# Another order at the head of the routing stage: weight splits, the first gate and up chunk, and when batches 2 and 3 are normalised

## Chip, core and metric

One core of a Trainium2 chip runs the whole program: a grouped convolution, an attention layer with sparse queries, and a mixture of experts with a shared expert. The metric is the device time of one execution in microseconds, as the median of several runs; lower is better. One execution was also recorded by the hardware profiler, and all rows below come from that one.

## What is computed

The part of the reference that matters here is the feed-forward layer. `x` is the layer-normalised input of 16384 tokens of 256 channels.

```python
gu = x @ shared_gate_up_w                       # 256 -> 2*512
shared = _silu(gu[:, :Is]) * gu[:, Is:] @ shared_down_w
shared = shared * jax.nn.sigmoid(x @ shared_gate_w)
logits = x @ gate_w                             # 16 experts
probs = jax.nn.softmax(logits.astype(jnp.float32), axis=-1)
w, idx = jax.lax.top_k(probs, TOP_K)            # 8 of 16
...
slot = jnp.minimum(pos, CAPACITY)               # 128 slots per expert, first come first served
...
return (y + shared).reshape(B, S, H)
```

## The kernel before

The program has four stages: `front_program` (convolution), `attention_program`, `routing_program` and `shared_program`. The change touches `routing_program` alone. It works on 16 batches of 1024 tokens. For each batch it loads the token rows (`load`, SP), takes mean and variance (`tile_statistics` and `statistics`, DVE), turns them into scale and shift (`layer_norm`, POOL), normalises eight tiles of 128 tokens (`normal_tiles`, ACT, line 2110), stores the normalised rows (`store`, SP), transposes them on PE (`turn`, line 2458, with `columns` on ACT copying each quarter out of PSUM, line 2118), computes the gate logits (`gate`, PE, line 2473), and chooses experts. Beside that it computes the shared expert for the first 512 tokens of each batch. Products are made in three passes of split operands: `x_hi` by ACT (`half_high`, line 2126), `x_lo` by DVE (`half_low`, line 2301). The weights are split once, `w_hi` and `down_hi` by ACT (lines 2186 and 2187), `w_lo` and `down_lo` by DVE (lines 2396 and 2398). `half_gate_up(b, g)` (PE, line 2513) makes a gate block and an up block of six matmuls each for chunk g of four; `half_gate` (ACT, line 2133) applies silu; `half_gated` and `half_act_low` (DVE, lines 2310 and 2315) and `half_act_high` (ACT, line 2139) follow; `half_down(b, a)` (PE, line 2527) makes two output tiles for each of a = 0, 1, and `half_rows(b, a)` (DVE, line 2326) adds them to rows that SP has loaded (`load_half`, line 1982). SP writes them back (`store_half`, line 1987).

The order is written out by hand. Each engine has a prologue and then a `body(b, k, s)` per batch, called here a pass; `drive` unrolls passes 0 to 3 and 10 to 15 and loops over the others. Each engine executes its own list strictly in order, and semaphores tie the lists together. SP's list is its DMA queue: in pass b it issues `load(b + 5)`, which waits until batch b + 3 is normalised because it overwrites that batch's buffer, then `store(b + 3)`, then the two routing stores, in pass 0 a load of 4096 KB of expert weights (line 2019), then `store_half(b)` and `load_half(b + 1)`.

In a usual pass ACT normalises batch b + 3, two tiles between the silu of one chunk and the next; PE turns batch b + 2; DVE takes the statistics of batch b + 4 and makes `x_lo` of batch b + 1. PE's two limits in the pass that the prediction uses are these waits:

```python
                    if m == 3 or m == 5 or m == 7:
                        before = (m - 3) // 2
                        pe.wait_ge(half_silu_ok, SHARED_CHUNKS * b + before + 1)
...
                if later(b) or a > 0:
                    pe.wait_ge(half_ok, HALF_TILES * b + 2 * a)
```

The first says that the up block of chunk 1 (m = 3) reuses a PSUM bank that silu of chunk 0 must have read; the second that `half_down(b, 1)` waits for `half_rows(b, 0)`.

In the prologue the first two batches are normalised and turned, the weights split, and batch 2 is normalised on ACT before pass 0.

Of the kernel before, what the change touches and what calls it, by code (L numbers as in the profile page):

```python
# [31 lines left out]
def later(b):  # L32
    return not isinstance(b, int) or b > 0
# [1732 lines left out]
def routing_program(nc, t2_rows, xn2_rows, route_tab, sg_tab, gate_w, shared_gate_w, expert_gu, expert_down,  # L1766
                    c_ident, c_later, c_slot, c_expert, shared_gu, shared_down, sw, er):

    with ExitStack() as ctx:
# [330 lines left out]
        def _(act):  # L2100
# [56 lines left out]
            def body(b, k, s):  # L2157
                exponents(b)
                if plus(b, 3):
                    normalise(b + 3, k + 1 + s, 1 - s)  # L2160
                for g in range(SHARED_CHUNKS):
                    half_gate(b, g)
                    if plus(b, 3):
                        normal_tiles(1 - s, 2 * g, 2 * g + 1)
                    half_act_high(b, g)
                    if plus(b, 3):
                        normal_tiles(1 - s, 2 * g + 1, 2 * g + 2)
                if plus(b, 2):
                    columns(b + 2, s, 0)
                    columns(b + 2, s, 1)  # L2170
                if plus(b, 1):
                    half_high(b + 1, 1 - s)
                if plus(b, 2):
                    columns(b + 2, s, 2)
                    columns(b + 2, s, 3)
                table(b)

            normalise(0, 0, 0)
            normal_tiles(0, 0, TILES)
            for j in range(4):  # L2180
                columns(0, 0, j)
            normalise(1, 0, 1)
            normal_tiles(1, 0, TILES)
            half_high(0, 0)
            act.wait_ge(shared_in, 32)
            act.activation(sw.w_hi[:, :, :], raw_gu, ACT.Copy).then_inc(hi_ok, 1)
            act.activation(sw.down_hi[:, :, :], raw_down, ACT.Copy).then_inc(hi_ok, 1)
            for j in range(4):
                columns(1, 1, j)
            normalise(2, 1, 0)  # L2190
            normal_tiles(0, 0, TILES)
# [22 lines left out]
        def _(dve):  # L2214
# [115 lines left out]
            def body(b, k, s):  # L2330
# [11 lines left out]
                half_act_low(b, 3)  # L2342
                if isinstance(b, int) and b == B - 1:
                    first_rows()
# [49 lines left out]
            half_low(0, 0)  # L2394
            dve.wait_ge(hi_ok, 1)
            dve.tensor_tensor(sw.w_lo[:, :, :], raw_gu, sw.w_hi[:, :, :].bitcast(F32), ALU.subtract).then_inc(split_ok, 1)
            dve.wait_ge(hi_ok, 2)
# [3 lines left out]
            all_statistics(3)  # L2401
# [47 lines left out]
        def _(pe):  # L2449
# [81 lines left out]
            def body(b, k, s):  # L2531
                pe.wait_ge(xl_ok, b + 1)
                half_gate_up(b, 0)
# [25 lines left out]
            gate(0, 0, 1)  # L2559
            for j in range(4):  # L2560
                turn(1, 1, j)
# [509 lines left out]
```

## Time and profile before

| what | value |
|---|---|
| median of 3 runs | 3493.83 us (3485.55 to 3504.91) |
| profiled execution, its own time | 3485.16 us |
| its span in the trace | 3483.4 us |
| PE busy | 2986.5 us, 86% of the span |
| DVE busy | 2139.9 us, 61% |
| ACT busy | 1669.7 us, 48% |
| POOL busy | 675.2 us, 19% |

"Busy" is a share of the whole span and so a mean over stages with different limits. The routing stage runs from about 2669 us to beyond 3074 us of the trace, and its head, which the change rewrites, is the first 70 us of it. Start times below are from the span's start. The granted clock of PE is a share of full speed: 1.00 is 2.4 GHz, 0.50 is 1.2 GHz.

### The profile page before, as it was taken

The numbers are of one execution on the slowest core, as the hardware profiler recorded it, in microseconds if no ns is written. First come the engines' busy times: TensorE is split into PE (matmuls) and PEld (weight loads), VectorE is DVE, ScalarE is ACT, GpSimd is POOL, SyncE is SP. The second block draws the span as 40 slices with busy tenths as digits, with TensorE's granted clock in tenths as the row PEclk, the third lists the DMA queues.
The fourth block names the chain that finished last, engine by engine and source line by source line (L and its number), as shares of the span: only waits on it lengthen the run. The fifth ranks groups of instructions, "written<-read, shape, count | busy, mean of one in ns | idle before, by whom it ended". The sixth has DMA issues, their size and how long they took to land. (4 is left out here: it accounts for less than half of the span.)

```text
span 3483.4 us, 67580 instructions
## 1 busy us (share of the span) xinstructions
PE 2986.5 (86%) x21008; PEld 2388.0 (69%) x21008; DVE 2139.9 (61%) x7608; ACT 1669.7 (48%) x3061; POOL 675.2 (19%) x632
## 2 busy tenths in 40 slices
PE   7995888889888898898888988889856999968999
PEld 3443677767667676676766767677645788857888
DVE  4653776576776766767757576676753676643443
ACT  2653654544545546455454454544523566523333
POOL 4882020220201202112022020220220100041000
PEclk9997998889999989999998888999977999989999
DMA  5984443232332323424323242332313644334433
GB/s 164 283 260 141 111 103 92 83 93 80 96 100 85 95 77 85 112 75 107 89 84 91 70 109 71 85 104 62 86 56 101 194 131 138 104 100 127 147 121 109
DMA packets 277043, 385.20 MB, mean 111 GB/s; under 512 B 42704, under 2 KB 213856, under 8 KB 272736
## 3 DMA queue, kind: packets, MB, share of 16 engines
q1 hardware_dynamic: 266336, 358.76, 35.8%
q0 software_dynamic: 10496, 24.13, 2.9%
q8 instruction: 71, 1.16, 0.1%
q14 instruction: 140, 1.15, 0.1%
HBM read 149.75 MB, written 96.67 MB: 71 GB/s over the span
## 5 line engine op out<-in xcount | busy, mean ns | idle before, releaser
L1253 DVE CUSTOM_DVE_ANT_0 a_gain<-a_ps_sc,a_gain 128x256 f32<-128x256 f32 x2048 | 769.4, 421 | 335.6 <-ACT a_gain L1043 211.3
L1543 PE MATMUL a_ps_sc<-a_k_st,a_q_st 128*128 128x256 f32 x4096 | 809.9, 331 | 142.7 <-DVE a_mx L1253 113.8
L1043 ACT ACTIVATE a_gain<-a_ps_sc 128x512 f32<-128x512 f32 x1024 | 593.7, 598 | 511.0 <-PE a_ps_sc L1543 407.9
L1543 PEld LDWEIGHTS a_ps_sc<-a_k_st,a_q_st 128*128 128x128 f32 x4096 | 618.5, 209 | 291.0 <-DVE a_mx L1253 185.4
L913 POOL DMA_INDIRECT a_xr<-xn_tok,a_pick_row x80 | 77.6, 970 | 1692.3 <-DVE a_pick_row L1296 1598.0
L426 PE MATMUL f_ps_conv<-f_pad,f_w_all 32*32 32x512 f32 x4608 | 211.3, 626 | 10.6 <-DMA f_bias_t<-conv_b 9.2
L1610 PEld LDWEIGHTS a_ps_w<-a_probT,a_v_tok 128*128 128x128 f32 x1536 | 206.9, 217 | 16.2 <-issue 15.5
L1610 PE MATMUL a_ps_w<-a_probT,a_v_tok 128*128 128x128 f32 (+1 forms) x1536 | 213.3, 302 | 0.5 <-ACT a_probT L1074 0.5
L1588 PE MATMUL a_ps_w<-a_kT,a_q_bd 128*128 128x512 f32 (+1 forms) x384 | 201.8, 659 | 10.3 <-DVE a_q_bd L1306 7.1
L931 POOL TENSOR_SCALAR a_hot<-a_iota,a_pick_f 128x256 fp32r<-128x256 f32 (+1 forms) x160 | 180.4, 1142 | 1.4
L1253 DVE DVE_READ_ACCUMULATOR2_ANT a_mx<- 128x1 f32 x2048 | 169.7, 83 | 0.0
L1058 ACT ACTIVATE a_prob<-a_ps_w,a_mneg 128x1024 f32<-128x1024 f32 (+1 forms) x80 | 89.1, 1114 | 145.0 <-DVE a_mneg L1319 145.0
L1314 DVE TENSOR_REDUCE a_rmax<-a_ps_w 128x1 f32<-128x1024 f32 (+1 forms) x80 | 97.7, 1222 | 97.8 <-PE a_ps_w L1588 97.7
L1635 PE MATMUL a_ps_w<-a_d_hi,a_hot 128*128 128x256 f32 x640 | 150.9, 290 | 1.0 <-issue 1.0
L426 PEld LDWEIGHTS f_ps_conv<-f_pad,f_w_all 32*32 32x32 f32 x4608 | 84.0, 105 | 82.0 <-issue 72.7
L1635 PE MATMUL a_ps_w<-a_d_lo,a_hot 128*128 128x256 f32 x512 | 132.0, 289 | 0.0
L2852 DVE TENSOR_TENSOR s_act_f<-s_silu,s_ps_gu 128x512 f32<-128x512 f32 x64 | 44.1, 688 | 140.7 <-ACT s_silu L2789 140.7
L1635 PEld LDWEIGHTS a_ps_w<-a_d_hi,a_hot 128*128 128x128 f32 x640 | 121.1, 199 | 2.9 <-issue 2.9
L1588 PEld LDWEIGHTS a_ps_w<-a_kT,a_q_bd 128*128 128x128 f32 (+1 forms) x384 | 64.0, 183 | 81.9 <-issue 69.0
L2513 PE MATMUL r_ps_g<-r_x_hi,s_w_hi 128*128 128x512 f32 x256 | 106.9, 418 | 8.7 <-ACT r_w_down L2133 8.4
L2925 PE MATMUL s_ps_gu<-s_xT_hi,s_w_hi 128*128 128x512 f32 x256 | 104.6, 409 | 1.4 <-DVE s_xT_lo L2843 1.4
L1449 PE MATMUL a_ps_w<-a_wv_hi,a_xT_hi 128*128 128x256 f32 x256 | 80.0, 312 | 28.0 <-DVE a_row_next L1236 28.0
(277 smaller groups left out, 6595.1 us busy)
## 6 DMA issues: line engine op xcount, KB each, us to landing
a_q_st<-a_q_hi SPq DMA_DIRECT2D x256, 128.0 KB
a_q_st<-a_q_lo SPq DMA_DIRECT2D x256, 128.0 KB
f_xin<-x SPq DMA_DIRECT2D x32, 512.0 KB, 8.3
f_xres<-x SPq DMA_DIRECT2D x64, 256.0 KB, 4.5
t_tok<-f_t_sb SPq DMA_DIRECT2D x16, 1024.0 KB, 7.8
xn_tok<-f_xn_sb SPq DMA_DIRECT2D x16, 1024.0 KB, 4.5
a_xn<-xn_tok SPq DMA_DIRECT2D x16, 1024.0 KB, 6.0
a_k_st<-a_ks_hi SPq DMA_DIRECT2D x512, 32.0 KB
```

Of the source, the lines that this page charges most:

```text
L426: ins = pe.matmul(ps_conv[32 * j:32 * j + 32, q, :], w_all[32 * q:32 * q + 32, h, tap, :], pad[32 * q:32 * q + 32, s, h, y:y + HH, WIDE * ...
L931: pool.tensor_scalar(hot[0:n, a % 2, c, :], iota[0:n, :], pick_f[0:n, c:c + 1], -2.0 * P * a, ALU.subtract, ALU.is_equal).then_inc(hot_ok, 1)
L1043: act.activation(gain[:, u % 2].rearrange("p a s -> p (a s)"), ps_sc[:, u % 2, 1, :], ACT.Relu).then_inc(s_gain, 1)
L1058: act.activation(prob[0:n, :], ps_w[0:n, 2:4, :].rearrange("p a f -> p (a f)"), ACT.Exp, bias=mneg[0:n, c:c + 1], scale=SCALE, accum_out=p ...
L1253: ins = dve.tensor_tensor_reduce(gain[:, u % 2, j, :], ps_sc[:, u % 2, 0, HALF * j:HALF * j + HALF], gain[:, u % 2, j, :], 1.0, NEG, ALU.a ...
L1314: dve.tensor_reduce(rmax[0:n, c:c + 1], ps_w[0:n, 2:4, :].rearrange("p a f -> p (a f)"), AX.X, ALU.max).then_inc(rmax_ok, 1)
L1543: ins = pe.matmul(ps_sc[:, u % 2, part, HALF * j:HALF * j + HALF], q_st[:, s, P * i:P * i + P], k_st[:, s, j, HALF * part:HALF * part + HA ...
L1588: ins = pe.matmul(ps_w[0:n, 2 + y, :], q_bd[:, j, 0:n], kT[:, m, tok(y)], start=(j == 0), stop=(j == len(halves) - 1))
L1610: ins = pe.matmul(ps_w[:, 0, j * P:j * P + n], v_tok[:, i, P * m:P * m + P], probT[:, i, 0:n], start=(i == 0), stop=(i == TILES - 1))
L1635: ins = pe.matmul(ps_w[:, a, C * i:C * i + C], hot[:, a % 2, c, P * i:P * i + P], part[:, c, :], start=(c == 0 and part is d_hi), stop=(n ...
L2513: ins = pe.matmul(ps_g[:, HALF_RING[m], :], w[:, h, cols], x[:, h, :], start=(i == 0), stop=(i == len(passes) - 1))
L2925: ins = pe.matmul(ps_gu[:, g % 2, u, :], w[:, h, cols], x[:, h, at], start=(i == 0), stop=(i == len(passes) - 1))
```

## The change

Four engines' lists are written in another order; every instruction of before is still there.

- ACT makes `w_hi` right after batch 0 is normalised, `x_hi` of batch 0 and `down_hi` right after batch 0's columns, and only then normalises batch 1. Batch 2 is no longer normalised in the prologue: its tiles stand between the silus of pass 0, where batch 3's stood. Batch 3 is normalised in one piece at the end of pass 0.
- DVE makes `w_lo` before `x_lo` of batch 0, and takes the statistics of batch 3 in pass 0, behind the last `half_act_low`.
- PE makes gate and up block of chunk 0 of batch 0 ahead of the turns of batch 1, and leaves them out of pass 0.

```diff
--- before.py
+++ after.py
@@ -2155,16 +2155,20 @@
                                ).then_inc(tab_ok, 1)
 
             def body(b, k, s):
+                opening = isinstance(b, int) and b == 0
+                slot_of = 0 if opening else 1 - s
                 exponents(b)
-                if plus(b, 3):
+                if opening:
+                    normalise(2, 1, 0)
+                elif plus(b, 3):
                     normalise(b + 3, k + 1 + s, 1 - s)
                 for g in range(SHARED_CHUNKS):
                     half_gate(b, g)
                     if plus(b, 3):
-                        normal_tiles(1 - s, 2 * g, 2 * g + 1)
+                        normal_tiles(slot_of, 2 * g, 2 * g + 1)
                     half_act_high(b, g)
                     if plus(b, 3):
-                        normal_tiles(1 - s, 2 * g + 1, 2 * g + 2)
+                        normal_tiles(slot_of, 2 * g + 1, 2 * g + 2)
                 if plus(b, 2):
                     columns(b + 2, s, 0)
                     columns(b + 2, s, 1)
@@ -2174,21 +2178,22 @@
                     columns(b + 2, s, 2)
                     columns(b + 2, s, 3)
                 table(b)
+                if opening:
+                    normalise(3, 1, 1)
+                    normal_tiles(1, 0, TILES)
 
             normalise(0, 0, 0)
             normal_tiles(0, 0, TILES)
+            act.wait_ge(shared_in, 32)
+            act.activation(sw.w_hi[:, :, :], raw_gu, ACT.Copy).then_inc(hi_ok, 1)
             for j in range(4):
                 columns(0, 0, j)
+            half_high(0, 0)
+            act.activation(sw.down_hi[:, :, :], raw_down, ACT.Copy).then_inc(hi_ok, 1)
             normalise(1, 0, 1)
             normal_tiles(1, 0, TILES)
-            half_high(0, 0)
-            act.wait_ge(shared_in, 32)
-            act.activation(sw.w_hi[:, :, :], raw_gu, ACT.Copy).then_inc(hi_ok, 1)
-            act.activation(sw.down_hi[:, :, :], raw_down, ACT.Copy).then_inc(hi_ok, 1)
             for j in range(4):
                 columns(1, 1, j)
-            normalise(2, 1, 0)
-            normal_tiles(0, 0, TILES)
             drive(body, act)
 
             def rows_turned(e):
@@ -2340,6 +2345,8 @@
                 count(b)
                 half_gated(b, 3)
                 half_act_low(b, 3)
+                if isinstance(b, int) and b == 0:
+                    all_statistics(3)
                 if isinstance(b, int) and b == B - 1:
                     first_rows()
                 if plus(b, 4):
@@ -2391,14 +2398,13 @@
             dve.wait_ge(const_in, 16 * N_CONST)
             dve.tensor_copy(later_t[:, :], later_f[:, :]).then_inc(later_ok, 1)
             all_statistics(1)
-            half_low(0, 0)
             dve.wait_ge(hi_ok, 1)
             dve.tensor_tensor(sw.w_lo[:, :, :], raw_gu, sw.w_hi[:, :, :].bitcast(F32), ALU.subtract).then_inc(split_ok, 1)
+            half_low(0, 0)
             dve.wait_ge(hi_ok, 2)
             dve.tensor_tensor(sw.down_lo[:, :, :], raw_down, sw.down_hi[:, :, :].bitcast(F32), ALU.subtract
                               ).then_inc(split_ok, 1)
             all_statistics(2)
-            all_statistics(3)
             drive(body, dve)
 
             all_wide = le[:, :].rearrange("p (e t) -> p e t", e=EXPERTS)
@@ -2529,8 +2535,9 @@
                 ins.then_inc(half_down_pe, 1)
 
             def body(b, k, s):
-                pe.wait_ge(xl_ok, b + 1)
-                half_gate_up(b, 0)
+                if later(b):
+                    pe.wait_ge(xl_ok, b + 1)
+                    half_gate_up(b, 0)
                 half_gate_up(b, 1)
                 if plus(b, 1):
                     gate(b + 1, 1 - s, 0)
@@ -2557,6 +2564,9 @@
             pe.wait_ge(gate_in, 32)
             gate(0, 0, 0)
             gate(0, 0, 1)
+            pe.wait_ge(xl_ok, 1)
+            pe.wait_ge(split_ok, 1)
+            half_gate_up(0, 0)
             for j in range(4):
                 turn(1, 1, j)
             pe.wait_ge(later_ok, 2)
```

How the lists move. ACT in the prologue, before, down to the first silu (line 2133; `r_w_down` is the buffer in which silu's result lies, `e_y` holds the raw shared weights):

```order
L2110 ACTIVATE r_xn<-r_t,r_l_shift,r_l_rstd 128x256 x8
L2118 ACTIVATE r_xT<-r_ps_t 128x512 x4
L2110 ACTIVATE r_xn<-r_t,r_l_shift,r_l_rstd 128x256 x8
L2126 ACTIVATE r_x_hi<-r_xT 128x1024
L2186 ACTIVATE s_w_hi<-e_y 128x2048
L2187 ACTIVATE s_down_hi<-e_y 128x1024
L2118 ACTIVATE r_xT<-r_ps_t 128x512 x4
L2110 ACTIVATE r_xn<-r_t,r_l_shift,r_l_rstd 128x256 x8
L2146 ACTIVATE r_sg_exp<-r_logits 128x8
L2148 ACTIVATE r_expo<-r_below_max 128x128
L2133 ACT_TABLE_LOAD
L2133 ACTIVATE r_w_down<-r_ps_g 128x512
```

The same stretch of ACT's list now:

```order
L2110 ACTIVATE r_xn<-r_t,r_l_shift,r_l_rstd 128x256 x8
L2188 ACTIVATE s_w_hi<-e_y 128x2048
L2118 ACTIVATE r_xT<-r_ps_t 128x512 x4
L2126 ACTIVATE r_x_hi<-r_xT 128x1024
L2192 ACTIVATE s_down_hi<-e_y 128x1024
L2110 ACTIVATE r_xn<-r_t,r_l_shift,r_l_rstd 128x256 x8
L2118 ACTIVATE r_xT<-r_ps_t 128x512 x4
L2146 ACTIVATE r_sg_exp<-r_logits 128x8
L2148 ACTIVATE r_expo<-r_below_max 128x128
L2133 ACT_TABLE_LOAD
L2133 ACTIVATE r_w_down<-r_ps_g 128x512
```

The split of the weights has moved ahead of batch 0's columns and of batch 1, and one run of eight `r_xn` tiles is gone from the way to the first silu.

ACT at the end of pass 0, before, from the first two columns of batch 2 (`r_xT`) to the exponentials of batch 1:

```order
L2118 ACTIVATE r_xT<-r_ps_t 128x512 x2
L2126 ACTIVATE r_x_hi<-r_xT 128x1024
L2118 ACTIVATE r_xT<-r_ps_t 128x512 x2
L2154 ACTIVATE r_tab<-r_ps_b 128x256
L2146 ACT_TABLE_LOAD
L2146 ACTIVATE r_sg_exp<-r_logits 128x8
L2148 ACTIVATE r_expo<-r_below_max 128x128
```

The same stretch of ACT's list now:

```order
L2118 ACTIVATE r_xT<-r_ps_t 128x512 x2
L2126 ACTIVATE r_x_hi<-r_xT 128x1024
L2118 ACTIVATE r_xT<-r_ps_t 128x512 x2
L2154 ACTIVATE r_tab<-r_ps_b 128x256
L2110 ACTIVATE r_xn<-r_t,r_l_shift,r_l_rstd 128x256 x8
L2146 ACT_TABLE_LOAD
L2146 ACTIVATE r_sg_exp<-r_logits 128x8
L2148 ACTIVATE r_expo<-r_below_max 128x128
```

Eight `r_xn` tiles, batch 3, now stand between the copy of the routing table (`r_tab`) and the next pass.

DVE at the end of pass 0, before, from the last `half_gated` (`r_w_down<-r_w_down,r_ps_g`) and `half_act_low` (`r_act_lo`) on:

```order
L2310 TENSOR_TENSOR r_w_down<-r_w_down,r_ps_g 128x512
L2315 TENSOR_TENSOR r_act_lo<-r_w_down,r_act_hi 128x512
L2222 BN_STATS r_l_stats<-r_t 128x6 x4
L2301 TENSOR_TENSOR r_x_lo<-r_xT,r_x_hi 128x1024
L2326 SCALAR_TENSOR_TENSOR r_w_down<-r_ps_g,r_sg,r_w_down 128x256 x2
L2222 BN_STATS r_l_stats<-r_t 128x6 x4
```

The same stretch of DVE's list now:

```order
L2315 TENSOR_TENSOR r_w_down<-r_w_down,r_ps_g 128x512
L2320 TENSOR_TENSOR r_act_lo<-r_w_down,r_act_hi 128x512
L2227 BN_STATS r_l_stats<-r_t 128x6 x8
L2233 BN_AGGR r_l_mv<-r_l_stats 128x2 x8
L2237 TENSOR_SCALAR r_l_var<-r_l_mv 128x8
L2238 TENSOR_SCALAR r_l_neg<-r_l_mv 128x8
L2227 BN_STATS r_l_stats<-r_t 128x6 x4
L2306 TENSOR_TENSOR r_x_lo<-r_xT,r_x_hi 128x1024
L2331 SCALAR_TENSOR_TENSOR r_w_down<-r_ps_g,r_sg,r_w_down 128x256 x2
```

The statistics of batch 3 (eight tiles, then aggregates) now stand ahead of those of batch 4 and of `x_lo` of batch 1.

## Rows read from the trace of the kernel before

**Rows 1.** Stretches: length; busy PE, PEld, DVE, ACT, POOL; clock; DMA share; GB/s.

```profile
2684.00:2704.40 20.40, 18.64 (x82) 16.16 (x82) 12.49 (x43) 12.50 (x20) 2.76 (x3) 0.63 0.67 206
2711.70:2723.00 11.30, 11.26 (x34) 9.20 (x35) 5.71 (x35) 4.77 (x9) 0.00 (x0) 0.50 0.57 189
2739.50:2762.70 23.20, 23.20 (x157) 20.38 (x156) 16.48 (x68) 14.86 (x26) 2.13 (x3) 1.00 0.94 314
```

**Rows 2.** Timeline of PE, the head: start, duration, line, tiles, [idle before <-releaser].

```profile
2688.87 6.98 PE L2473 MATMUL r_ps_b<-r_w_gate,r_xT 128*128 128x18 f32 x32 [0.78 <-ACT r_xT L2118]
...
2699.89 0.47 PE L2513 MATMUL r_ps_g<-r_x_hi,s_w_hi 128*128 128x512 f32 x1 [0.38 <-issue]
...
2711.74 0.79 PE L2513 MATMUL r_ps_g<-r_x_hi,s_w_hi 128*128 128x512 f32 x1 [7.42 <-ACT r_w_down L2133]
```

**Rows 3.** Timeline of ACT, the head (columns as in Rows 2).

```profile
2694.43 1.90 ACT L2186 ACTIVATE s_w_hi<-e_y 128x2048 fp32r<-128x2048 f32 x1
...
2698.96 1.18 ACT L2118 ACTIVATE r_xT<-r_ps_t 128x512 f32<-128x512 f32 x2 [0.69 <-PE r_ps_t L2458]
2705.44 4.04 ACT L2110 ACTIVATE r_xn<-r_t,r_l_shift,r_l_rstd 128x256 f32<-128x256 f32 x8 [5.30 <-POOL r_l_shift L2044]
2709.38 0.20 ACT L2146 ACTIVATE r_sg_exp<-r_logits 128x8 f32<-128x8 f32 x1
...
2711.09 0.60 ACT L2133 ACTIVATE r_w_down<-r_ps_g 128x512 f32<-128x512 f32 x1
```

**Rows 4.** Timeline of ACT, second pass (batch 1).

```profile
2739.49 0.60 ACT L2133 ACTIVATE r_w_down<-r_ps_g 128x512 f32<-128x512 f32 x1
...
2750.95 0.59 ACT L2110 ACTIVATE r_xn<-r_t,r_l_shift,r_l_rstd 128x256 f32<-128x256 f32 x1
...
2756.55 0.39 ACT L2154 ACTIVATE r_tab<-r_ps_b 128x256 f32<-128x256 f32 x1
...
2762.72 0.60 ACT L2133 ACTIVATE r_w_down<-r_ps_g 128x512 f32<-128x512 f32 x1
```

**Rows 5.** Timeline of PE, second pass.

```profile
2749.44 1.03 PE L2458 MATMUL r_ps_t<-r_ident,r_xn 128*128 128x128 f32 x8
...
2756.17 0.39 PE L2527 MATMUL r_ps_g<-s_down_hi,r_act_hi 128*128 128x256 f32 x1
```

**Rows 6.** Timeline of DVE, head and second pass.

```profile
2703.39 2.71 DVE L2222 BATCH_NORM_STATS2 r_l_stats<-r_t 128x6 f32<-128x256 f32 x8
...
2751.68 1.40 DVE L2222 BATCH_NORM_STATS2 r_l_stats<-r_t 128x6 f32<-128x256 f32 x4
2753.48 1.23 DVE L2301 TENSOR_TENSOR r_x_lo<-r_xT,r_x_hi 128x1024 fp32r<-128x1024 f32 x1 [0.40 <-ACT r_x_hi L2126]
2755.24 0.88 DVE L2326 SCALAR_TENSOR_TENSOR r_w_down<-r_ps_g,r_sg,r_w_down 128x256 f32<-128x256 f32 x2 [0.53 <-PE r_ps_g L2527]
...
2759.32 0.88 DVE L2326 SCALAR_TENSOR_TENSOR r_w_down<-r_ps_g,r_sg,r_w_down 128x256 f32<-128x256 f32 x2 [0.70 <-PE r_ps_g L2527]
```

**Rows 7.** Timeline of SP, its DMA queue's issues.

```profile
2728.33 0.38 SPq L1966 DMA_DIRECT2D r_t<-t_rows  x1
...
2734.12 0.45 SPq L2019 DMA_DIRECT2D r_w_gu<-L_ffn_expert_gate_up_w  x1
...
2746.69 1.27 SPq L1982 DMA_DIRECT2D r_w_down<-t_rows  x1
```

**Rows 8.** DMA issues near 2709, 2734 and 2746: size, us from issue to landing.

```profile
r_t<-t_rows SPq DMA_DIRECT2D x1, 1024.0 KB, 6.4
...
r_w_gu<-L_ffn_expert_gate_up_w SPq DMA_DIRECT2D x1, 4096.0 KB, 17.7
...
r_w_down<-t_rows SPq DMA_DIRECT2D x1, 512.0 KB, 7.8
```

**Rows 9.** Timeline of PE in the attention stage, one idle stretch.

```profile
2454.39 1.92 PE L1557 MATMUL a_ps_sc<-a_top_f,a_head_of 16*128 16x34 f32 x8 [5.18 <-DVE a_top_f L1282]
```

**Rows 10.** Stretches, the clock behind that idle stretch.

```profile
2453.60:2463.60 10.00, 8.71 (x36) 8.01 (x37) 6.42 (x30) 3.58 (x6) 1.90 (x2) 0.50 0.53 128
```

## The prediction

> **What bounds the kernel.** I read the stretches of the routing stage first, then PE's timeline for its idle time, then ACT's, DVE's and SP's lists at the places that end that idle time. The last-ended chain of waits says little here: it reaches back only into the final stage. In an ordinary pass PE is busy for all of its 23.2 us at clock 1.00 [rows 1], so an idle PE or a half clock in this stage goes straight into the span. The head is worse. PE stands idle for 7.42 us, from 2704.32 to 2711.74, waiting for the first silu on ACT [rows 2]. ACT is late since it waits 5.30 us for POOL's shift of batch 2, normalises that batch for 4.04 us, and only then comes to exponentials and silu at 2711.09 [rows 3]. After the idle stretch PE works at clock 0.50 for 11.3 us [rows 1]. So pass 0, silu to silu, lasts 28.40 us (2711.09 to 2739.49) where pass 1 lasts 23.23 [rows 3, 4].
>
> **Part 1: an earlier first silu.** w_hi (1.90 us, [rows 3]) now runs ahead of batch 0's columns; part of it overlaps the first turn, so I take the gate matmuls 0.4 us later: end 2688.87 + 6.98 + 0.4 = 2696.25 [rows 2]. `x_lo` and `w_lo` are made while they run; without that cover the 1.90 would count whole. Then come the twelve moved matmuls. Eighteen of them took 2699.89 to 2704.32 at the high clock [rows 2], 0.246 each, 0.49 at half clock. The clock of the stretch 2684.0 to 2704.4 averages 0.63 [rows 1], that is, it rose at 2684.0 + 20.4 x (1 - 0.26) = 2699.1. Up to there 5.8 of the twelve are done, the other 6.2 take 1.5: 2700.6. The turns and columns of batch 1 took 4.3 us before (2695.85 to 2700.14, [rows 2, 3]), nearly all at half clock; at the high one at least half of that, and I take 3.0, since the copies do not speed up. ACT stands behind those columns, then needs 1.71 from exponential to silu [rows 3]: first silu at 2700.6 + 3.0 + 1.7 = **2705.3, 5.8 us earlier**. If the clock stays low throughout it is 2696.25 + 5.9 + 4.3 + 1.7 = 2708.2, only 2.9 earlier. PE, with six more matmuls to do first, idles about 1.5 us there instead of 7.42.
>
> **Part 2: what pass 0 now carries.** I lay pass 1's rows, at full clock, under it. From a silu at S, ACT ends the eighth tile at S + 12.05 [rows 4], while PE begins to turn the batch after next at S + 9.95 [rows 5]. In pass 0 these tiles are now batch 2's, the very batch that PE turns: PE waits 2.1 us. SP's load of batch 4 also waits for those tiles and lands 6.4 us after issue [rows 8], at S + 18.45; it was issued ahead of pass 0 before. DVE wants that data at S + 12.19, or, behind the statistics of batch 3 (2.71 us plus aggregates, 3.7 in all by [rows 6]), at S + 15.9. So the moved statistics themselves are covered by the load, and DVE waits for the load until S + 18.45. Behind it are queued four statistics (1.40), `x_lo` of batch 1 (1.23) and `half_rows(0, 0)` (0.88) [rows 6], ending at S + 21.95; PE's second half_down waits for these and starts at S + 22.0 instead of S + 16.68 [rows 5]. All behind it is 5.3 late: the next silu comes at S + 23.23 + 5.3 = S + 28.55. Pass 0 thus lasts about as long as before: the gain of the full clock is spent on the late load. POOL's shift of batch 3 and the count copy queued behind it are needed a pass later and cost nothing. The next silu is at **2705.3 + 28.55 = 2733.85, against 2739.49: still 5.6 ahead**.
>
> **Part 3: SP's queue takes it back.** Normalising batch 3 now follows the table copy. That copy ended at S + 17.45 [rows 4]; with PE's 2.1 us and the eight tiles' 4.04 [rows 3], batch 3 is ready at S + 23.6 = 2728.9. SP issues the load of batch 5 only then: before it went at 2728.33 [rows 7], so in absolute time nothing is earlier. Behind it in the same queue stand the 4096 KB of expert weights and the load of the shared rows of batch 1. These landed at 2734.12 + 17.7 = 2751.8 and 2746.69 + 7.8 = 2754.49 [rows 7, 8], the latter 26.2 us after the load of batch 5 was issued. DVE needed those rows at 2755.24 [rows 6]: only 0.75 us of slack. Now the table is copied before the queue gets there, so the weights can be issued up to 2.3 us sooner after X, and the rows land between X + 23.9 and X + 26.2. I take 25.6, because the DMA share of 0.94 in that pass [rows 1] leaves little room to go faster: 2728.9 + 25.6 = 2754.5. `half_rows(1, 0)` could start at 2733.85 + 15.75 = 2749.6 and starts at 2754.55 instead. Against 2755.24, **0.7 us is left of the 5.6** (2.4 to 0.1 by the two bounds).
>
> **Part 4: the clock behind the new wait.** PE would start the second half_down of batch 1 at 2733.85 + 16.68 = 2750.5 [rows 5] and gets its data 0.93 us after 2754.55, at 2755.5: 5.0 us idle. The nearest row is an idle stretch of 5.18 us ahead of 2454.39 [rows 9], behind which the clock stood at 0.50 up to 2463.6 [rows 10]: 9.2 us of work at half speed, 4.6 us lost. The bounds are nothing, if the clock holds, and half of 11.3 us [rows 1], 5.6. I take the nearest, 4.6.
>
> **Sum:** -0.7 + 4.6 = +3.9 us on the profiled 3485.16 us, about 3489. That execution is below the median of the runs shown, 3493.83; on the median it is 3497.7, and I say 3498. The case's own range is -2.4 + 0 to -0.1 + 5.6, some 3491 to 3500.
>
> **Rivals.**
> - *The gain reaches the end.* If the shared rows of batch 1 land in time at 2749.6, the 5.6 to 5.8 us stay: 3488. For it: PE's idle time does shrink. Against it: the three landings came in the order of issue, 2751.8 before 2754.49 [rows 7, 8]. The Trainium skill (DMA: Bandwidth & Descriptors, section Queues, rings and completion order) says that completion is not first-in-first-out per issuing engine; by that the half block need not wait for the weights, and this rival would hold. The rows so far do not show such overtaking. It decides when the landing is less than 20.7 us behind batch 3. Chance 0.12.
> - *The clock holds in pass 1.* Only the 0.7 us remain: 3493. For it: the idle time is a single one between dense work. Against it: rows 9 and 10. Chance 0.18.
> - *Slower: the clock is lost in pass 0 as well.* Place: behind the two new idle stretches of 1.5 and 2.1 us between the first silu and the turns of batch 2. Price: one more low stretch like that of rows 10, 4.6 us, which delays the normalised batch 3 and so the whole queue: +8.5, 3502. It decides if the clock is 0.50 at any time between 2706 and 2722, or has not risen by 2701. For it: the clock was at 0.50 for 11.3 us in this very pass [rows 1]; against: the old idle stretch was 7.42 us. The Trainium skill (TensorE: Matmul & The Clock Gate, section HAM oscillation — how this bites in real kernels) has a loop in which repeated waits keep throttling the array anew and cost more than the waits; by that rule a change that trades one long idle stretch for several is the loser, and the time is this rival's. Chance 0.25.
>
> That the change does not do what it says I rule out: the lists show the order.
>
> **How the numbers follow.** The forecast has 0.45. All four cases lie within 0.25% of the median, and about 0.5% (17.5 us) is what a measurement of this kernel can tell from no change; the three runs alone span 19 us. So faster and slower get only what such a spread may do: 0.03 and 0.04, no difference 0.93. The range reaches from the first rival (3488) to the third (3502), and 4 to 6 us further on each side for the median's own spread: 3484 to 3508.
>
> **What would show it.** Right: first silu near 2705; PE idle for about 2 us ahead of the turns of batch 2 and 3 us ahead of the second half_down of pass 0; DVE waiting for the load of batch 4; the load of batch 5 still issued near 2729; DVE's `half_rows(1, 0)` waiting for a DMA for about 5 us, and clock 0.50 behind it. Wrong: that DVE row waiting for PE as before, passes 0 and 1 together near 52 us instead of 57 to 61, or a head in which the first silu comes no earlier than 2708.

## The result and the profile after

| | before | after |
|---|---|---|
| median of 4 runs, first comparison | 3491.51 us (3485.55 to 3504.91) | 3531.82 us (3521.09 to 3545.44) |
| profiled execution, its span | 3485.16 us, 3483.4 | 3528.35 us, 3526.6 |
| mean granted clock | 0.915 | 0.901 |

The ratio is 1.0109 [1.0069, 1.0148]: slower by 40 us, where 3498 us had been forecast and 3508 was the upper end. Medians here and below are of all runs; ratios and intervals leave out runs more than 1.5% above the fastest of their kernel, which takes away 4 of the 12 runs of `chunk_only` and one or two runs of the kernel before in each later comparison.

The first question is where in the program those 40 us lie. Timeline of SP in the kernel before, the first load of the routing stage and `store_half` of pass 0:

```profile
2669.12 0.38 SPq L1966 DMA_DIRECT2D r_t<-t_rows  x1
...
2737.00 9.65 SPq L1987 DMA_DIRECT2D t_rows<-r_w_down  x1
```

And SP in the kernel after: that load, and then the issues in pass 0.

```profile
2709.24 0.38 SPq L1966 DMA_DIRECT2D r_t<-t_rows  x1
...
2755.90 0.37 SPq L1966 DMA_DIRECT2D r_t<-t_rows  x1
...
2772.17 0.38 SPq L1966 DMA_DIRECT2D r_t<-t_rows  x1
...
2775.59 0.50 SPq L2019 DMA_DIRECT2D r_w_gu<-L_ffn_expert_gate_up_w  x1
2776.13 12.27 SPq L1987 DMA_DIRECT2D t_rows<-r_w_down  x1
2788.44 1.31 SPq L1982 DMA_DIRECT2D r_w_down<-t_rows  x1
```

The routing stage begins 40.12 us later (2709.24 against 2669.12) of the 43.2 by which the span is longer. These 40 us were lost in stages whose code the change leaves alone; what it rewrites begins after them. So the stage has to be read from its own first load, and every time in the next table is counted from there.

| us from the first load of the routing stage | before | forecast | after |
|---|---|---|---|
| first silu of batch 0 | 41.97 | 36.2 | 34.58 |
| first silu of batch 1 | 70.37 | 64.7 | 65.94 |
| `half_rows(1, 0)` on DVE | 86.12 | 85.4 | 87.05 |
| first silu of batch 2 | 93.60 | 97.5 | 95.94 |
| last silu | 405.54 | | 406.23 |
| end of the span | 814.28 | | 817.36 |

(The forecast column is the prediction's times less 2669.12; 97.5 is 93.60 and its sum of +3.9.) Inside the stage the change does the kind of thing that was forecast: ahead by 7.4, then by 4.4, then behind by 2.3.

ACT in the kernel after, the pass 0 of batch 0, against [rows 3, 4]:

```profile
2743.82 0.60 ACT L2133 ACTIVATE r_w_down<-r_ps_g 128x512 f32<-128x512 f32 x1
...
2766.86 1.09 ACT L2118 ACTIVATE r_xT<-r_ps_t 128x512 f32<-128x512 f32 x2 [7.47 <-PE r_ps_t L2464]
...
2768.09 4.05 ACT L2110 ACTIVATE r_xn<-r_t,r_l_shift,r_l_rstd 128x256 f32<-128x256 f32 x8
...
2775.18 0.60 ACT L2133 ACTIVATE r_w_down<-r_ps_g 128x512 f32<-128x512 f32 x1
```

PE, against [rows 2, 5]:

```profile
2729.55 4.61 PE L2479 MATMUL r_ps_b<-r_w_gate,r_xT 128*128 128x18 f32 x32 [0.78 <-ACT r_xT L2118]
2733.99 0.77 PE L2519 MATMUL r_ps_g<-r_x_hi,s_w_hi 128*128 128x512 f32 x1
...
2739.14 1.03 PE L2464 MATMUL r_ps_t<-r_ident,r_xn 128*128 128x128 f32 x8
...
2744.47 0.50 PE L2519 MATMUL r_ps_g<-r_x_hi,s_w_hi 128*128 128x512 f32 x1 [1.50 <-ACT r_w_down L2133]
...
2755.92 1.88 PE L2464 MATMUL r_ps_t<-r_ident,r_xn 128*128 128x128 f32 x8 [1.99 <-ACT r_xn L2110]
...
2775.83 0.50 PE L2519 MATMUL r_ps_g<-r_x_hi,s_w_hi 128*128 128x512 f32 x1 [1.12 <-ACT r_w_down L2133]
...
2797.22 0.58 PE L2533 MATMUL r_ps_g<-s_down_hi,r_act_hi 128*128 128x256 f32 x1 [4.36 <-DVE r_w_down L2331]
```

DVE, against [rows 6]:

```profile
2762.36 1.41 DVE L2227 BATCH_NORM_STATS2 r_l_stats<-r_t 128x6 f32<-128x256 f32 x4 [2.57 <-DMA r_t<-t_rows]
...
2766.48 0.88 DVE L2331 SCALAR_TENSOR_TENSOR r_w_down<-r_ps_g,r_sg,r_w_down 128x256 f32<-128x256 f32 x2 [1.58 <-PE r_ps_g L2533]
...
2782.80 0.20 DVE L2284 RECIPROCAL r_sg<-r_sg_den 128x8 f32<-128x8 f32 x1 [2.23 <-DMA sg_tab<-r_sg]
...
2796.29 0.88 DVE L2331 SCALAR_TENSOR_TENSOR r_w_down<-r_ps_g,r_sg,r_w_down 128x256 f32<-128x256 f32 x2 [4.74 <-DMA r_w_down<-t_rows]
```

Stretches of the kernel after, two of its head and then from the first silu on (length; busy PE, PEld, DVE, ACT, POOL; clock; DMA share; GB/s), against [rows 1]:

```profile
2729.00:2732.60 3.60, 3.05 (x26) 3.08 (x26) 3.11 (x3) 3.16 (x5) 2.74 (x2) 0.94 1.04 353
2734.00:2739.00 5.00, 5.00 (x13) 3.94 (x14) 3.19 (x18) 1.90 (x4) 1.84 (x2) 0.50 0.28 47
...
2743.80:2755.90 12.10, 9.46 (x55) 7.59 (x55) 8.83 (x42) 8.52 (x17) 0.00 (x0) 1.00 0.06 19
2755.90:2766.10 10.20, 10.18 (x48) 10.18 (x49) 6.24 (x24) 2.14 (x3) 2.08 (x3) 0.51 0.68 218
2766.10:2775.20 9.10, 8.61 (x54) 7.30 (x52) 4.74 (x21) 8.28 (x16) 1.84 (x2) 0.99 0.12 24
2775.20:2797.20 22.00, 16.22 (x113) 14.31 (x113) 12.37 (x50) 13.04 (x23) 0.29 (x1) 1.00 1.08 376
2797.20:2801.00 3.80, 3.79 (x19) 3.79 (x20) 2.27 (x14) 0.00 (x0) 1.32 (x1) 0.57 0.95 331
```

The idle 7.42 us ahead of the second up block have become 1.50, as forecast. PE then waits 1.99 us for ACT's tiles of batch 2, and behind that wait, not in the next pass, the clock stands near 0.50 for 10.2 us. In the 12.10 us before it fell PE had been busy for 9.46. DVE's last row shows the wait for SP's queue: `half_rows(1, 0)` waited for PE before and now waits 4.74 us for the load that SP issued at 2788.44. That issue had stood behind a `store_half` which occupied the queue for 12.27 us, right behind the 4096 KB of expert weights. In the kernel before the same store occupied the queue for 9.65 us. What has moved is the load of batch 5 ahead of both: it is issued 62.93 us after the first load, where it had been 59.21.

**The 40 us.** The attention stage works through 16 images, most of them some 140 us each. Every image has stretches of a few us at half clock. Some have a long one, and those take 144 to 150 us. Stretches of the kernel before at the same place of two images, a long one and a short one:

```profile
668.00:672.00 4.00, 3.52 (x27) 2.92 (x25) 2.27 (x9) 2.62 (x5) 0.00 (x0) 1.00 0.00 0
672.00:676.00 4.00, 2.90 (x13) 2.04 (x13) 2.83 (x16) 2.73 (x6) 0.00 (x0) 0.87 0.01 2
676.00:680.00 4.00, 4.00 (x21) 3.66 (x22) 1.96 (x11) 2.45 (x5) 0.00 (x0) 0.50 0.02 4
...
692.00:696.00 4.00, 4.00 (x35) 4.00 (x34) 2.31 (x9) 0.00 (x0) 0.00 (x0) 0.99 0.45 178
...
956.00:960.00 4.00, 4.00 (x28) 3.24 (x28) 1.87 (x4) 1.85 (x4) 0.00 (x0) 1.00 0.00 0
960.00:964.00 4.00, 2.45 (x13) 1.67 (x13) 2.78 (x14) 3.17 (x6) 0.00 (x0) 1.00 0.00 0
964.00:968.00 4.00, 3.66 (x33) 3.26 (x32) 2.86 (x16) 2.58 (x6) 0.00 (x0) 1.00 0.00 0
...
972.00:976.00 4.00, 4.00 (x32) 3.83 (x32) 1.55 (x7) 1.46 (x3) 0.00 (x0) 1.00 0.95 375
```

PE in the kernel before, what precedes the fall in the first, and the same instructions in the second:

```profile
672.11 0.50 PE L1543 MATMUL a_ps_sc<-a_k_st,a_q_st 128*128 128x256 f32 x2 [0.58 <-DVE a_mx L1253]
...
673.01 0.51 PE L1543 MATMUL a_ps_sc<-a_k_st,a_q_st 128*128 128x256 f32 x2 [0.40 <-ACT a_gain L1043]
...
674.09 2.56 PE L1543 MATMUL a_ps_sc<-a_k_st,a_q_st 128*128 128x256 f32 x10 [0.58 <-DVE a_mx L1253]
...
960.89 0.50 PE L1543 MATMUL a_ps_sc<-a_k_st,a_q_st 128*128 128x256 f32 x2 [0.59 <-DVE a_mx L1253]
...
961.78 0.50 PE L1543 MATMUL a_ps_sc<-a_k_st,a_q_st 128*128 128x256 f32 x2 [0.39 <-ACT a_gain L1043]
...
962.86 1.43 PE L1543 MATMUL a_ps_sc<-a_k_st,a_q_st 128*128 128x256 f32 x8 [0.58 <-DVE a_mx L1253]
```

Three short idle times of the same lengths stand there in both images, and what follows differs: within the matmuls from 674.09 on the clock falls and stays at 0.50 up to 692, behind 962.86 it holds. Counted in slices of 1 us, such a low stretch (13.6 to 17.1 us) comes in 7 images of the execution of before and in 11 of that of after; one of 34 us at the end of the last image stands in both and is not counted. Four more of 17.1 us at half clock are 34 us. Another 5.5 were lost ahead of the first image, whose matmuls of line 1557 begin at 454.62 us against 449.17. Together that is the 40.

### The profile page after: what moved, and what is told of

It is laid out like the page before. It is cut to its first block and busy times, and to the rows that moved or that the text cites. A ratio compares the mean times of both kernels' runs of the same rounds, so it can differ in the third digit from the quotient of the medians.

```text
span 3526.6 us, 67581 instructions
## 1 busy us (share of the span) xinstructions
PE 3023.5 (86%) x21008; PEld 2423.1 (69%) x21008; DVE 2139.7 (61%) x7608; ACT 1673.4 (47%) x3061; POOL 678.7 (19%) x632
## 5 line engine op out<-in xcount | busy, mean ns | idle before, releaser
L1543 PE MATMUL a_ps_sc<-a_k_st,a_q_st 128*128 128x256 f32 x4096 | 821.2, 335 | 140.9 <-DVE a_mx L1253 112.8
L1543 PEld LDWEIGHTS a_ps_sc<-a_k_st,a_q_st 128*128 128x128 f32 x4096 | 631.2, 214 | 287.4 <-DVE a_mx L1253 181.8
L1610 PEld LDWEIGHTS a_ps_w<-a_probT,a_v_tok 128*128 128x128 f32 x1536 | 219.8, 229 | 16.2 <-issue 15.5
L1610 PE MATMUL a_ps_w<-a_probT,a_v_tok 128*128 128x128 f32 (+1 forms) x1536 | 226.0, 313 | 0.5 <-ACT a_probT L1074 0.5
L1269 DVE MAX8 a_top<-a_m_work 16x8 f32<-16x1024 f32 x80 | 97.2, 1215 | 10.9 <-DVE a_row_next L1236 3.6
```

What stands on the lines that cost most here:

```text
L1269: dve.max(top8[:, r, :], m_work[:, :]).then_inc(top_step, 1)
L1543: ins = pe.matmul(ps_sc[:, u % 2, part, HALF * j:HALF * j + HALF], q_st[:, s, P * i:P * i + P], k_st[:, s, j, HALF * part:HALF * part + HA ...
L1610: ins = pe.matmul(ps_w[:, 0, j * P:j * P + n], v_tok[:, i, P * m:P * m + P], probT[:, i, 0:n], start=(i == 0), stop=(i == TILES - 1))
```

## The experiments

Two theories stand against each other from here on. **A**: the 40 us belong to the attention stage's clock, which falls in more or fewer images from one execution to the next whatever stands behind it, and the change itself is worth a few us in its own stage. The **rival**: the slowdown belongs to the changed program and comes back whenever it runs, through the new order as a whole, through one half of it, or through any edit that shifts what follows.

### The change once more, a neutral edit, and each half alone

Four kernels shared 35 runs of the kernel before on one chip: 3517.04 us, from 3482.47 to 3536.28.

`after_again` is the changed kernel, unedited.

> The changed kernel once more, beside the kernel before on the same chip. Theory A (chance of an execution): the attention stage, whose lists the change does not touch, takes one of two lengths per image (about 140 or 147 to 150 us in the two traces), and how many are long differs from execution to execution; then the times of both kernels overlap, the ratio is 1.000 to 1.004, and the number of long images in this profile differs from the 9 or 10 seen first. Theory B (belongs to the program as built): the ratio is 1.009 to 1.013 again, the profile has about ten long images again, and the attention stage ends about 40 us later than before's. Theory C (the routing stage itself is slower): routing from its first load to the third silu is over 20 us longer; the first trace says 2.4 us.

Measured: 3505.3 us (3481.78 to 3515.13, 12 runs), 0.9966 [0.9934, 0.9997]. The same kernel that was 1.1% slower is now not slower at all, with an interval that does not touch the first one. A too had missed: it forecast 1.000 to 1.004. The head of its routing stage repeats: first silus at 34.51, 65.87 and 95.87, `half_rows(1, 0)` at 86.87; the last silu comes at 407.68. The attention stage had 9 long low stretches this time, and the first load came at 2686.5.

`before_swap` is the kernel before with two loads of constants exchanged in SP's list.

```diff
-            sp.dma_start(slot[:, :], c_slot[:, :], allow_slow_non_contiguous=True).then_inc(const_in, 16)
             sp.dma_start(expert[:, :], c_expert[:, :].broadcast_to([P, EXPERTS])).then_inc(const_in, 16)
+            sp.dma_start(slot[:, :], c_slot[:, :], allow_slow_non_contiguous=True).then_inc(const_in, 16)
```

> The kernel before with two small constant loads of the routing prologue issued in the other order (0.5 KB and 8 KB, both waited for by the same count). Routing itself: no change within 0.3 us. Theory A: ratio 0.997 to 1.003, and the count of long images is as variable as before's. Theory B: any edit of the program can move the attention stage, so the ratio may be anything from 0.99 to 1.012 with the count of long images changed, and all runs of this kernel agree on that; if it is the lists of PE, ACT and DVE alone that matter, ratio 0.998 to 1.002.

Measured: 3509.53 us (3490.64 to 3531.81), 0.9974 [0.9942, 1.0006]. Its profiled execution had 11 long low stretches and the first load at 2704.8, nearly what the changed kernel had shown in the first comparison, while its routing stage is that of before (41.90, 70.33, 93.55). So 11 stretches need no change of the order. Ten of them stand behind the three short idle times; one, of 17 us, begins near 598, where PE waits 2.94 us ahead of line 1557, so that is a second place where the clock can stay down. This edit changes nothing of weight, yet its ratio is 0.9974: ratios so near to 1 are not read as gains below.

`chunk_only` has the weight splits and the first gate and up chunk moved ahead, and leaves batches 2 and 3 where they were. Of the change it takes over these hunks, with their counterparts:

```diff
+            act.wait_ge(shared_in, 32)
+            act.activation(sw.w_hi[:, :, :], raw_gu, ACT.Copy).then_inc(hi_ok, 1)
             for j in range(4):
                 columns(0, 0, j)
...
+            half_low(0, 0)
...
+            half_gate_up(0, 0)
             for j in range(4):
                 turn(1, 1, j)
```

> The change without its second half: weight splits and the first gate and up chunk are moved ahead, but batch 2 is normalised in the prologue and batch 3 in pass 0 as before. Routing: first silu about 3 us earlier than before, counted from the stage's first load; the queue is not held up, so the rows of batch 1 come in time and 3 to 8 us stay at the end of pass 1. Theory A: total ratio 0.996 to 1.001. Theory B: the attention stage takes a length of its own, ratio off by up to 1.2% either way.

Measured: 3503.76 us (3460.64 to 3527.05), 0.9943 [0.9901, 0.9985]; the two medians of all runs give 0.9962. A's range was 0.996 to 1.001. First silus at 40.67, 68.13 and 91.34, last at 401.86: the first silu gains only 1.3 us, since batch 2 still stands before it on ACT, but nothing is given back, and 2.3 us remain at the third silu (93.60 before). The expected sizes, 3 us and 3 to 8, were missed on the low side.

`batches_only` is the other half:

```diff
+                if opening:
+                    normalise(2, 1, 0)
...
+                    normalise(3, 1, 1)
+                    normal_tiles(1, 0, TILES)
...
-            normalise(2, 1, 0)
-            normal_tiles(0, 0, TILES)
...
+                    all_statistics(3)
```

> The other half alone: batch 2 is normalised in pass 0 and batch 3 at its end, weight splits and first chunk as before. Routing: first silu about 5 us earlier than before, counted from the stage's first load; the load of batch 4 and the queue behind batch 3 take it back as in the changed kernel: half_rows of batch 1 waits 3 to 5 us for a DMA, and the third silu comes 0 to 4 us later than before. Theory A: total ratio 0.999 to 1.003. Theory B: ratio off by up to 1.2% either way.

Measured: 3506.89 us (3487.0 to 3535.14), 0.9988 [0.9953, 1.0023]. First silus at 37.26, 67.01 and 95.64: 4.7 us ahead, then 2.0 behind. The wait is here too. DVE in this kernel:

```profile
2775.78 0.88 DVE L2331 SCALAR_TENSOR_TENSOR r_w_down<-r_ps_g,r_sg,r_w_down 128x256 f32<-128x256 f32 x2 [4.78 <-DMA r_w_down<-t_rows]
```

And DVE in `chunk_only`, the same instruction, waiting for PE alone as in [rows 6]:

```profile
2742.62 0.87 DVE L2327 SCALAR_TENSOR_TENSOR r_w_down<-r_ps_g,r_sg,r_w_down 128x256 f32<-128x256 f32 x2 [0.53 <-PE r_ps_g L2528]
```

In these profiles the cost in the routing stage thus comes with moving batches 2 and 3. In totals, all four lie within 0.6% of before, whose own runs differ by 54 us from lowest to highest. The rival that the changed program is lastingly 40 us slower falls with `after_again`.

### The queue put in order

`after_queue` is the changed kernel with SP's pass 0 in another order: what is due first is issued first, ahead of the load that waits for batch 3.

```diff
+                opening = isinstance(b, int) and b == 0
+                if opening:
+                    store_routes(b)
+                    store_half(b)
+                    load_half(b + 1)
                 if plus(b, 5):
                     load(b + 5, k + 2 + s, 1 - s)
...
-                store_half(b)
-                if plus(b, 1):
-                    load_half(b + 1)
+                else:
+                    store_routes(b)
+                    store_half(b)
+                    if plus(b, 1):
+                        load_half(b + 1)
```

> The changed kernel with SP's list of pass 0 in another order: the routing stores, the store of batch 0's shared rows and the load of batch 1's come first, then the load of batch 5, the store of batch 3 and the 4096 KB of expert weights. Theory of the prediction (the queue behind batch 3 takes the gain back): half_rows of batch 1 waits for no DMA, and neither does the reciprocal of the shared gate; pass 1 lasts 23 to 25 us instead of 30.0, and the third silu comes 88 to 91 us after the stage's first load, where the kernel before has 93.6 and the changed one 95.9. Rival (the wait is of PE's or DVE's own making): pass 1 stays near 30 us.

SP in `after_queue`, pass 0:

```profile
2718.61 0.38 SPq L1987 DMA_DIRECT2D t_rows<-r_w_down  x1
2719.04 0.51 SPq L1982 DMA_DIRECT2D r_w_down<-t_rows  x1
2719.59 0.81 SPq L1966 DMA_DIRECT2D r_t<-t_rows  x1
...
2721.41 3.98 SPq L2023 DMA_DIRECT2D r_w_gu<-L_ffn_expert_gate_up_w  x1
```

DVE in `after_queue`, `half_rows(1, 0)`:

```profile
2736.85 0.88 DVE L2337 SCALAR_TENSOR_TENSOR r_w_down<-r_ps_g,r_sg,r_w_down 128x256 f32<-128x256 f32 x2 [0.53 <-PE r_ps_g L2539]
```

The DMA wait is gone, and the pass from the second to the third silu takes 23.23 us (66.48 to 89.71) as in the kernel before; in the changed kernel it took 30.00. The third silu comes 6.2 us earlier than in the changed kernel and 3.9 earlier than in before, although the first came 1.9 later than in the changed one (36.47). This settles Part 3's mechanism: the order in SP's queue took the gain that was left. Its only execution took 3468.21 us, with 5 long low stretches in the attention stage, so its total says nothing about the edit.

### The thin stretch of the attention stage filled

`fill_there` is the kernel before; in units 48 to 51 of each image, those around the three idle times, PE issues each score matmul twice. The second writes the same product into the same place. That adds 16 matmuls per image.

```diff
-                        for j in range(2):
+                        for j in (0, 1, 0, 1) if 48 <= u < 52 else (0, 1):
```

`fill_elsewhere` is its control: the same number of matmuls doubled, in units 38 to 41.

> The kernel before, in which the matmuls of four score units of each image (48 to 51 of 64, between the last output chunk and the last transposes of probabilities, where PE has four short idle times of 0.3 to 0.6 us in about 6 us) are issued twice with the same operands into the same place; 16 matmuls more per image, of 0.12 us each. Theory A1 (those idle times make the clock fall for some 17 us there in some images and not in others, and this is what makes images long): no or almost no long image is left, the routing stage begins at 2615 to 2645 us instead of 2659 to 2709, the total falls to 0.980 to 0.990 of before and its spread narrows. Theory A2 (images are long for another reason, such as the memory, and the low clock comes with it): 5 to 11 long images as in the six profiles so far, total 1.000 to 1.010.

> Control: the same doubling for four other units (38 to 41), which stand between denser work. Theory A1: 4 to 12 long images as before, and up to 29 us more if the 16 matmuls per image lie on the path. If long images vanish here as well, it is the added work as such and not the place.

Measured: `fill_there` 3449.91 us (3444.57 to 3456.99, 6 runs) against 3496.94 of before (11 runs, 3473.76 to 3527.76), 0.9865 [0.9809, 0.9921]. PE in `fill_there`, the place of the three idle times in the same image as 672.11 above:

```profile
664.99 1.63 PE L1543 MATMUL a_ps_sc<-a_k_st,a_q_st 128*128 128x256 f32 x8 [0.35 <-DVE a_mx L1253]
...
666.97 2.65 PE L1543 MATMUL a_ps_sc<-a_k_st,a_q_st 128*128 128x256 f32 x20 [0.34 <-DVE a_mx L1253]
```

Stretches of `fill_there` there:

```profile
664.00:668.00 4.00, 3.16 (x20) 2.55 (x21) 2.68 (x14) 2.91 (x5) 0.00 (x0) 1.00 0.01 2
668.00:672.00 4.00, 4.00 (x38) 3.80 (x36) 2.61 (x15) 2.94 (x6) 0.00 (x0) 1.00 0.02 4
672.00:676.00 4.00, 3.43 (x30) 3.14 (x29) 1.65 (x10) 0.00 (x0) 0.00 (x0) 1.00 0.01 2
676.00:680.00 4.00, 4.00 (x30) 3.44 (x29) 1.19 (x5) 1.46 (x3) 0.00 (x0) 1.00 0.84 332
```

The idle times shrink from 0.58, 0.40 and 0.58 us to 0.35 and 0.34, the clock holds, and no image of that execution has a long low stretch behind this place; the first load comes at 2630.7. `fill_elsewhere` took 3516.13 us in its only execution, with 9 long low stretches: matmuls added elsewhere don't help. So the place matters, and the low stretch hangs on PE's thin work there; whether the shorter idle times or the added work keep the clock up is not separated. The runs of before span 54 us here (11 runs), those of `fill_there` 12 (6 runs).

With the attention stage quieter, the routing stage can be compared. Four kernels with the same fill shared 11 runs of the kernel before (3505.98 us, 3486.76 to 3540.81): before, after, `after_queue` and `chunk_only`.

> The kernel before with the doubled matmuls of units 48 to 51 once more, as the base for the next three on the same chip, now that the attention stage varies little. 3445 to 3457 us as in its first runs.

> The changed kernel with the same doubling. Theory of the prediction (the change itself costs 3 to 5 us in the routing stage: third silu 95.9 us after the stage's first load against 93.7): median 2 to 6 us above before_fill. Rival (the first comparison's 37 us belong to the change): over 20 us above it. Rival (the ratio 0.9966 of the second comparison is the change's gain): 5 to 15 us below it.

> The changed kernel with SP's list of pass 0 in the other order and with the doubling. Third silu near 89.7 us after the stage's first load, so 4 us below before_fill and 6 to 8 us below after_fill; it should be the fastest kernel here.

> The first half of the change alone (weight splits and first chunk ahead, batches 2 and 3 as before), with the doubling. Third silu near 91.3 us after the stage's first load, so about 2 us below before_fill, between before_fill and queue_fill.

| with the fill | median of 6 (lowest to highest) | ratio to before | first silus of batches 0, 1, 2 | last silu |
|---|---|---|---|---|
| `before_fill` | 3452.67 (3449.02 to 3460.94) | 0.9846 [0.9798, 0.9894] | 41.96, 70.41, 93.64 | 405.45 |
| `after_fill` | 3450.41 (3447.37 to 3458.25) | 0.9842 [0.9794, 0.9889] | 34.72, 66.08, 96.18 | 408.04 |
| `queue_fill` | 3447.75 (3440.91 to 3451.27) | 0.9831 [0.9784, 0.9878] | 34.64, 65.99, 89.24 | 399.49 |
| `chunk_fill` | 3442.54 (3438.92 to 3451.51) | 0.9817 [0.9769, 0.9864] | 39.65, 64.39, 87.58 | 397.86 |

`after_fill` and `before_fill` differ by 2.3 us with ranges of 11 and 12: the change as a whole makes no difference that these runs can tell, in either direction, and a lasting 40 us are excluded. The 2 to 6 us above `before_fill` that had been expected did not show in the medians. In the trace it is still 2.5 us behind at the third silu and 2.6 at the last. `queue_fill`, expected 6 to 8 us below `after_fill`, is 2.7 below it. `chunk_fill` is the fastest kernel of this study, 1.8% below before, most of it from the fill: its median is 10.1 us below `before_fill`, where 2 had been expected. That it would beat `queue_fill` was not expected either. Its pass 0 took 24.74 us from silu to silu, where that of `chunk_only` took 27.46. Stretches from the first silu on, of `chunk_only` and then of `chunk_fill`:

```profile
2699.40:2709.80 10.40, 9.72 (x32) 8.39 (x33) 5.70 (x35) 5.10 (x11) 0.00 (x0) 0.53 0.53 173
...
2677.50:2682.30 4.80, 4.17 (x18) 3.59 (x18) 4.01 (x29) 3.16 (x6) 0.00 (x0) 0.59 0.99 320
```

The clock is low in both, but for half as long in `chunk_fill`. That is no work of the order: `fill_elsewhere`, whose routing lists are those of before, had a pass 0 of 24.95 us too, with its third silu at 90.42 and its last at 400.78, against 93.60 and 405.54. So one profile's third silu can move by 3 us by the clock in pass 0 alone. (The profiled execution of `chunk_fill` also has one long low stretch in the attention stage, from 2289 on, at the wait ahead of line 1557, which the fill does not touch.) Like against like, `chunk_only` is 2.3 us ahead of before, and `chunk_fill` 2.8 ahead of `fill_elsewhere`.

## Why the prediction missed, step by step

**The step that failed** is in "How the numbers follow": that about 0.5% (17.5 us) is what a measurement can tell from no change, "the three runs alone span 19 us", and "4 to 6 us further on each side for the median's own spread". The medians of the same kernel before went 3491.51, 3517.04, 3496.94 and 3505.98 in four comparisons, a span of 25.5 us, and single runs of it from 3473.76 to 3540.81. The first ratio, 1.0109 with an interval that excludes 1.005, came from four runs each, and `after_again` puts the same kernel at 0.9966. The three runs shown were too few to give the spread, and the trace could have told it: the attention stage's images of 140 and of 147 to 150 us stand in the very execution that was profiled. I took rows 9 and 10 from that stage as a price for a lost clock and did not ask how often the clock is lost there from one execution to the next; the sum had no term for it, and the range 4 to 6 us. Between `after_queue` with 5 long low stretches and `after` with 11, the first load of the routing stage moved by 55 us (2654.6 and 2709.2); six stretches of 17.1 us at half clock are 51 of them. That is the swing beside a change worth 2 or 3 us.

**Part 1** was right in kind and low in size: the first silu came 7.4 us earlier, not 5.8, and PE idles 1.50 us as forecast. What was off is where the clock rises. It stood at 0.94 on average while PE did most of the gate matmuls, which took 4.61 us where 6.98 and 0.4 had been taken, and at 0.50 in the twelve moved ones, which took 5.15 us (2733.99 to 2739.14) where 4.35 had been.

**Part 2** was right in its waits: the load of batch 4 is issued 12.08 us behind the silu (12.05), PE waits 1.99 us (2.1), and DVE begins at 18.54 behind it (18.45), after 2.57 us of waiting for that load. The pass still took 31.36 us and not 28.55, since the clock fell behind the 1.99 us wait: 10.2 us at 0.51, 5.0 us of work lost. The rows show how 2.8 us of this reached the second silu. `half_rows(0, 0)`, kept 1.58 us by PE, started 22.66 us behind the first silu instead of 21.08. And ACT, kept 7.47 us by PE's turns, then worked without a pause through columns, table, the eight tiles of batch 3 and the exponentials up to the second silu, for which PE idled 1.12 us. The prediction had those tiles ready at S + 23.6, early enough; they were ready at S + 28.3. So the eight tiles that the change put there ended on the path, which the prediction had priced at nothing.

**Part 3** holds in its mechanism. The load of batch 5 is issued when batch 3 is normalised, and `half_rows(1, 0)` waits 4.74 us for a DMA. From the issue at 2772.17 to the start at 2796.29 it is 24.1 us (25.6 taken, bounds 23.9 and 26.2). Since pass 0 ran longer, `half_rows(1, 0)` starts 0.9 us behind the kernel before and not 0.7 ahead. The weights land at 2793.6 (2775.59 + 18.0 us) and the rows of batch 1 at 2796.2 (2788.44 + 7.8), in the order of issue, so the first rival, a landing in time, did not come about. `after_queue` shows that this queue takes what pass 0 has left of the gain. The prediction left out DVE's wait of 2.23 us for the store of the gates ahead of `r_sg`; it lies in front of the longer wait and costs nothing beside it.

**Part 4** put the lost clock in the wrong pass. Behind the 4.36 us idle the clock was low for only 3.8 us at 0.57, 1.6 us lost where 4.6 had been taken. The loss came in pass 0, in the place that the third rival named, and its condition was met: 0.51 from 46.7 us after the first load on, within its 36.9 to 52.9. But that rival counted both losses in full: +8.5 forecast, +2.3 measured at the third silu. The Trainium skill (TensorE: Matmul & The Clock Gate, section HAM oscillation — how this bites in real kernels) has repeated waits throttle the array each time, in a loop whose waits last some 3 to 5 us. Of the two places here the one behind 1.99 us lost the clock for 10.2 us, the one behind 4.36 us for 3.8.

**The sum**, +3.9, against +2.3 (+2.3 in `after_again`, +2.5 with the fill) at the third silu and +0.7 to +2.6 at the last: Parts 1 and 2 were mis-sized and Part 4 misplaced, with errors that partly cancel. That the change makes no measurable difference is what the later comparisons show; the range for a single median was too narrow for a kernel whose untouched stage swings by 55 us.

**What stays open.** Why four runs of each kernel fell so far apart in the first comparison: 13 of the 35 later runs of before reached the 3521 us that all four of the changed kernel reached, so four of four by independent chance is an estimated one in fifty, and none of the 12 runs of `after_again` did. The runs of one comparison may share something that no run here shows. Why one image loses the clock and the next does not, after idle times that read alike. Not tried: issuing the load of batch 4 from another queue, normalising batch 3 behind the second silu, and filling the 1.99 us wait of pass 0.

## What to carry to other kernels

Before a small change is forecast or judged, ask of the stages that it does not touch how far they move between executions: repeat units of one loop, side by side, show it in a single trace, and an interval from four runs does not contain it. Count a changed stage from its own first instruction, and its gain at the last point where the stages differ. When a step is moved earlier on the compute engines, move what depends on it in the DMA queue too, or the queue's old order gives the gain back.

## What the hardware showed that I had not expected

Behind idle times of 0.40 to 0.58 us, three of them within 3 us of thin work, the clock stood at 0.50 for up to 17.1 us in some images and not in others. The Trainium skill (TensorE: Matmul & The Clock Gate, section A second HAM failure mode: psum-queue depth-cycling) tells of short idle times between groups of matmuls, frequent enough that the clock swings between its two levels; the trace agrees, and 16 redundant matmuls per image removed the long low stretches at this place (3449.91 against 3496.94 us, 0.9865 [0.9809, 0.9921]). That was worth 1.35% and 1.54% in the two comparisons (`fill_there`, `before_fill`).

Behind a wait of 1.99 us the clock stood near one half for 10.2 us, behind one of 4.36 us for only 3.8: the length of an idle time did not tell how long the clock stayed down behind it.
